# Segment softmax laid out as full 128-row blocks and normalised before its product, in a fused attention kernel on one core

### What does this kernel compute?

```python
def step(carry, seg):
    mem, z = carry
    qq, kk, vv = seg
    sigma_q = elu(qq) + 1.0
    scores = einsum('bhsk,bhtk->bhst', qq, kk) / scale
    scores = where(causal_mask, scores, -inf)
    att_dot = softmax(scores, axis=-1) @ vv
    att_mem = sigma_q @ mem / (sigma_q @ z)
    sigma_k = elu(kk) + 1.0
    delta = vv - sigma_k @ mem / (sigma_k @ z)
    mem_new = mem + einsum('bhsk,bhsv->bhkv', sigma_k, delta)
    z_new = z + sigma_k.sum(axis=-2, keepdims=True).transpose(0, 1, 3, 2)
    att = beta * att_mem + (1.0 - beta) * att_dot
    out = att.reshape(B, 64, H * 128) @ Wo
    return (mem_new, z_new), out
```

### Which lines change?

A group's probabilities stand as two full blocks of 128 rows and 128 columns: the rows of block i are two halves t, its columns two halves r, and the 64x64 block (t, r) belongs to tile 2i+t or its like by the new pairing of the batches (a tile's halves are now batches 2t and 2t+1). No zeros are stored there any more. The exponential is one instruction of 128 rows instead of two of 64. VectorE sums 256 columns a group instead of 512, takes the reciprocal, and multiplies the probabilities by it (a new instruction), after which TensorE transposes two blocks instead of four. ScalarE copies their halves into the diagonal blocks of `pt`, in two instructions of 64 rows, where zeros were written once by ScalarE at the beginning of the program (GpSimd wrote those of `pbd` before). The product with the values needs no scaling, so VectorE adds it to `fromm` in one instruction (for g of 0, a copy of two tiles and an addition of two) instead of four. The order of the products, their banks and the bodies of all engines are rearranged.

```diff
-PRODUCTS = [("k", 0), ("q", 0), ("aT", 3), ("q", 1), ("sc", 0), ("PV", 0), ("V", 0), ("Wo", 0), ("aT", 0), ("k", 1),
-            ("PV", 1), ("k", 2), ("q", 2), ("PT", 3), ("V", 1), ("sc", 1), ("sc", 2), ("k", 3), ("sk", 0), ("V", 2),
-            ("sk", 1), ("PT", 0), ("PV", 2), ("q", 3), ("PT", 1), ("aT", 1), ("V", 3), ("sk", 2), ("sc", 3),
-            ("sk", 3), ("PT", 2), ("aT", 2), ("PV", 3)]
-BANKS = [3, 0, 1, 2, 0, 3, 1, 2, 0, 3, 1, 2, 0, 3, 1, 2, 0, 3, 1, 2, 0, 3, 1, 0, 2, 3, 1, 0, 2, 3, 1, 0, 2]
+PRODUCTS = [("q", 0), ("k", 0), ("aT", 3), ("q", 1), ("PV", 0), ("sc", 0), ("V", 0), ("Wo", 0), ("aT", 0), ("k", 1),
+            ("q", 2), ("PV", 1), ("k", 2), ("k", 3), ("sc", 1), ("sc", 2), ("sk", 0), ("V", 1), ("sk", 1), ("PT", 3),
+            ("PT", 0), ("PV", 2), ("V", 2), ("q", 3), ("PT", 1), ("aT", 1), ("sk", 2), ("V", 3), ("PT", 2),
+            ("aT", 2), ("sc", 3), ("sk", 3), ("PV", 3)]
+BANKS = [1, 2, 3, 0, 1, 2, 3, 0, 1, 2, 3, 0, 1, 2, 3, 0, 1, 2, 0, 3, 1, 0, 2, 3, 1, 0, 2, 3, 0, 1, 2, 3, 0]
...
-            pool.memset(pbd, 0.0).then_inc(consts, 1)
+            pool.memset(zero[:], 0.0).then_inc(consts, 1)
...
-                w = work[n.BANK[name]]
-                for jj in range(NJ):
-                    if g == 0 and jj < 2:
-
-                        ins = dve.tensor_scalar(fromm[:, 0, jj], w[:, jj * P:(jj + 1) * P], rinv[:, m, g, jj:jj + 1],
-                                                None, ALU.mult)
-                    else:
-                        ins = dve.scalar_tensor_tensor(out=fromm[:, g % 2, jj], in0=w[:, jj * P:(jj + 1) * P],
-                                                       scalar=rinv[:, m, g, jj:jj + 1], in1=fromm[:, g % 2, jj],
-                                                       op0=ALU.mult, op1=ALU.add)
-                ins.then_inc(freed[n.BANK[name]], 1)
+                w = work[n.BANK[name]][:].rearrange("p (j c) -> p j c", j=NJ)
+                both = slice(0, NJ)
+                if g == 0:
+
+                    dve.tensor_copy(fromm[:, 0, 0:2], w[:, 0:2])
+                    both = slice(2, NJ)
+                dve.tensor_tensor(fromm[:, g % 2, both], fromm[:, g % 2, both], w[:, both],
+                                  ALU.add).then_inc(freed[n.BANK[name]], 1)
...
-                dve.wait_ge(probs_ready, n.count(B, nth))
-                dve.tensor_reduce(rowsum[:, g], pbd[:, g], AX.X, ALU.add).then_inc(sum_ready, 1)
-                dve.wait_ge(sum_ready, n.count(B, nth))
-                dve.reciprocal(rinv[:, n.par if late else 1 - n.par, g], rowsum[:, g]).then_inc(rinv_ready, 1)
+                p = pr[:, g].rearrange("p i (r c) -> p (i r) c", r=2)
+                dve.wait_ge(probs_ready, nth)
+                dve.tensor_reduce(rowsum[:, g], p, AX.X, ALU.add).then_inc(sum_ready, 1)
+                dve.wait_ge(sum_ready, nth)
+                dve.reciprocal(rinv[:, g], rowsum[:, g]).then_inc(rinv_ready, 1)
+                dve.wait_ge(rinv_ready, nth)
+                dve.tensor_tensor(p, p, rinv[:, g].unsqueeze(2).to_broadcast([P, NJ, SEG]),
+                                  ALU.mult).then_inc(probs_scaled, 1)
...
+            act.wait_ge(consts, 8)
+            act.copy(pt.rearrange("p a b j c -> p (a b j c)"), zero[:].to_broadcast([P, 2 * B * NJ * P])).then_inc(pt_zeroed, 1)
...
-                for half in range(2):
-                    o = slice(SEG * half, SEG * half + SEG)
-                    ins = act.activation(pbd[o, g, :, SEG * half:SEG * half + SEG], sm[o, g % 2], ACT.Exp,
-                                         scale=SCALE)
-                ins.then_inc(probs_ready, 1)
+                act.activation(pr[:, g].rearrange("p i c -> p (i c)"), sm[:, g % 2].rearrange("p j c -> p (j c)"),
+                               ACT.Exp, scale=SCALE).then_inc(probs_ready, 1)
...
+                for r in range(2):
+                    ins = act.copy(pt[own(r), n.par if g == B - 1 else 1 - n.par, g, :, r * SEG:(r + 1) * SEG],
+                                   work[k][own(r), 0:NJ * SEG].rearrange("p (j c) -> p j c", j=NJ))
+                ins.then_inc(freed[k], 1)
...
-                pe.wait_ge(probs_ready, n.count(B, g + 1 + B * int(g < B - 1)))
+                pe.wait_ge(probs_scaled, n.count(B, g + 1 + B * int(g < B - 1)))
                 w, done = into(n, ("PT", g))
-                for j in range(NJ):
-                    ins = pe.transpose(w[:, j * P:(j + 1) * P], pbd[:, g, j], ident[:])
-                    if g == 2 and j == 0:
+                for i in range(2):
+                    ins = pe.transpose(w[:, i * P:(i + 1) * P], pr[:, g, i], ident[:])
+                    if g == 2 and i == 0:
...
```

More of the change, by code:

```diff
@@ L102, in sandwich @@
         ones_s = sb("ones_s", [P, 1])
+        zero = sb("zero", [P, 1])
         stats = sb("stats", [P, NT, 6])
@@ L110, in sandwich @@
         rowsum = sb("rowsum", [P, B, NJ])
-        rinv = sb("rinv", [P, 2, B, NJ])
+        rinv = sb("rinv", [P, B, NJ])
         wqkv = sb("wqkv", [P, 2, 3, DC, DK])
@@ L140, in sandwich @@
         pt = carve(2, B, NJ, P)
-        pbd = carve(B, NJ, P)
+        pr = carve(B, 2, P)
         sm = carve(2, NJ, SEG)
@@ L221, in sandwich @@
         consts = sem("consts")
+        pt_zeroed = sem("pt_zeroed")
         beta_e = sem("beta_e")
@@ L242, in sandwich @@
         rinv_ready = sem("rinv_ready")
+        probs_scaled = sem("probs_scaled")
         mem_written = sems("mem_written", 2)
@@ L480, in body @@
             def body(n):
+                plus_one(n, "q", 0)
                 plus_one(n, "k", 0)
-                plus_one(n, "q", 0)
                 plus_one(n, "q", 1)
+                plus_one(n, "q", 2)
                 plus_one(n, "k", 1)
-                plus_one(n, "q", 2)
                 plus_one(n, "k", 2)
@@ L589, in combine @@
                     return
-                m = (n.par + back) % 2
                 name = ("PV", g)
@@ L594, in combine @@
                     dve.wait_ge(fromm_ready[r], n.count(NSEG - 1, 2 * g + 1 - (NSEG - 1) * back))
-                dve.wait_ge(rinv_ready, n.count(B, g + 1 - B * back))
-                w = work[n.BANK[name]]
-                for jj in range(NJ):
-                    if g == 0 and jj < 2:
-                        ins = dve.tensor_scalar(fromm[:, 0, jj], w[:, jj * P:(jj + 1) * P], rinv[:, m, g, jj:jj + 1],
-                                                None, ALU.mult)
-                    else:
-                        ins = dve.scalar_tensor_tensor(out=fromm[:, g % 2, jj], in0=w[:, jj * P:(jj + 1) * P],
-                                                       scalar=rinv[:, m, g, jj:jj + 1], in1=fromm[:, g % 2, jj],
-                                                       op0=ALU.mult, op1=ALU.add)
-                ins.then_inc(freed[n.BANK[name]], 1)
+                w = work[n.BANK[name]][:].rearrange("p (j c) -> p j c", j=NJ)
[5 more added lines that the diff above has]
+                                  ALU.add).then_inc(freed[n.BANK[name]], 1)
             def seed_z(n):
@@ L657, in row_sums @@
                     return
-                nth = g + 1 + B * (1 - late)
-                dve.wait_ge(probs_ready, n.count(B, nth))
-                dve.tensor_reduce(rowsum[:, g], pbd[:, g], AX.X, ALU.add).then_inc(sum_ready, 1)
-                dve.wait_ge(sum_ready, n.count(B, nth))
-                dve.reciprocal(rinv[:, n.par if late else 1 - n.par, g], rowsum[:, g]).then_inc(rinv_ready, 1)
+                nth = n.count(B, g + 1 + B * (1 - late))
+                p = pr[:, g].rearrange("p i (r c) -> p (i r) c", r=2)
[6 more added lines that the diff above has]
+                                  ALU.mult).then_inc(probs_scaled, 1)
             def values(n, g):
@@ L695, in body @@
                 deltas(n, 1)
[L696 to L699, removed]
+                values(n, 0)
                 sigmas(n, "k", 0)
                 deltas(n, 2)
-                values(n, 0)
+                combine(n, 0)
+                scores_shift(n, 0)
+                row_sums(n, 3)
+                row_sums(n, 0)
+                sigmas(n, "q", 0)
+                sigmas(n, "q", 1)
                 deltas(n, 3)
-                sigmas(n, "q", 1)
                 combine(n, 1)
+                sigmas(n, "q", 2)
+                deltas(n, 4)
                 sigmas(n, "k", 1)
-                row_sums(n, 0)
-                deltas(n, 4)
                 scores_shift(n, 1)
+                scores_shift(n, 2)
+                sigmas(n, "k", 2)
                 values(n, 1)
-                scores_shift(n, 2)
                 deltas(n, 5)
-                sigmas(n, "k", 2)
+                row_sums(n, 1)
                 values(n, 2)
-                row_sums(n, 1)
+                sigmas(n, "k", 3)
                 combine(n, 2)
-                sigmas(n, "q", 2)
+                row_sums(n, 2)
                 deltas(n, 6)
-                sigmas(n, "k", 3)
                 values(n, 3)
@@ L722, in body @@
                 deltas(n, 7)
```

(99 more changed lines are left out.)

### Where does the old version spend its time?

How to read it: one execution, slowest core, us unless ns; L and a number is a source line. 1 busy time by engine, 2 the same in 40 slices (tenths; PEclk the granted TensorE clock), 3 DMA queues, 4 the chain that set the end, 5 groups by cost and what they waited for, 6 DMA issues and landing times.

```text
span 1248.0 us, 20852 instructions
## 1 busy us (share of the span) xinstructions
PE 1171.0 (94%) x7444; PEld 879.1 (70%) x7444; DVE 756.7 (61%) x2122; ACT 609.8 (49%) x1479; POOL 225.1 (18%) x247
## 2 busy tenths in 40 slices
PE   5999999999999999999999999975989999997984
PEld 3677788777887788877877788775656666663543
DVE  5675766757657676576765767748521111395687
ACT  3565755757557575575665756642323333331010
POOL 4211211111111111111111111102050100261111
PEclk9999999999999999999999999998799999998997
DMA  8000000000000000000000000023921111121012
GB/s 291 13 1 14 14 1 14 14 2 14 1 13 14 1 14 1 14 14 1 14 1 14 14 1 1 1 68 116 383 83 43 47 43 38 43 79 61 0 34 67
DMA packets 44227, 50.10 MB, mean 40 GB/s; under 512 B 3448, under 2 KB 39936, under 8 KB 44000
## 3 DMA queue, kind: packets, MB, share of 16 engines
q1 hardware_dynamic: 41488, 41.57, 10.2%
q0 software_dynamic: 2640, 7.21, 1.8%
HBM read 36.45 MB, written 12.32 MB: 39 GB/s over the span
## 4 chain that ended last, share of the span: by engine, by line
PE 85%; DVE 10%; POOL 2%; issue 2%; ACT 1%; DMA 0%; POOLq 0%; DVEq 0%; ACTq 0%
PE work L1324 18%; PE work L1569 9%; PE work L1339 9%; PE work L1406 9%; PE readp L1421 8%; PE memp L1443 6%; PE memp L1588 5%; PE work L1384 5%; PE work L1362 3%; PE work L1351 2%; PE work L1372 2%; PE work L1394 2%; DVE arena L743 2%; PE memp L1703 1%; PE memp L1580 1%
## 5 line engine op out<-in xcount | busy, mean ns | idle before, releaser
L477 POOL TENSOR_TENSOR arena<-arena,ones_s 128x512 f32<-128x512 f32 x128 | 132.7, 1042 | 656.9 <-ACT arena L1052 537.4
L1324 PE MATMUL work<-arena,wqkv 128*128 128x512 f32 x512 | 246.8, 606 | 1.2 <-ACT arena L1026 0.7
L1073 ACT ACTIVATE arena<-readp,rden 64x128 f32<-64x128 f32 x448 | 137.9, 356 | 39.2 <-DVE rden L624 34.6
L1084 ACT COPY mem<-memp 128x258 f32<-128x258 f32 x224 | 72.9, 378 | 164.7 <-PE memp L1443 138.8
L1569 PE MATMUL work<-arena 128*128 (+1 forms) x312 | 141.9, 598 | 0.0
L630 DVE SCALAR_TENSOR_TENSOR delta<-readp,rden,arena 64x128 f32<-64x128 f32 x384 | 134.5, 350 | 9.6
L1324 PEld LDWEIGHTS work<-arena,wqkv 128*128 128x128 f32 x512 | 87.4, 190 | 72.5 <-issue 63.1
L1421 PEld LDWEIGHTS readp<-mem,arena 128*128 128x128 f32 x896 | 113.9, 192 | 31.3 <-issue 28.7
L624 DVE RECIPROCAL rden<-readp 128x2 f32<-128x2 f32 x224 | 38.0, 170 | 158.3 <-PE readp L1421 153.5
L1339 PE MATMUL work<-wqkv,arena 128*128 128x128 f32 x1024 | 124.9, 275 | 0.0
L811 DVE TENSOR_TENSOR arena<-arena,work 128x512 f32<-128x512 f32 x39 | 26.8, 687 | 156.5 <-ACT arena L1212 156.5
(11 more groups left out here) (164 smaller groups left out, 1654.3 us busy)
## 6 DMA issues: line engine op xcount, KB each, us to landing
arena<-in_L_ffn_w_gate_up_dram SPq DMA_DIRECT2D x8, 1024.0 KB, 14.0
arena<-in_L_ffn_w_down_dram SPq DMA_DIRECT2D x8, 512.0 KB, 12.4
arena<-rows_by_expert SPq DMA_DIRECT2D x23, 128.0 KB, 2.0
outputs_by_expert<-arena POOLq DMA_DIRECT2D x23, 128.0 KB, 2.0
arena<-in_L_attn_x_dram SPq DMA_DIRECT2D x4, 512.0 KB, 5.4
wqkv<-in_L_attn_Wq_dram SPq DMA_DIRECT2D x16, 128.0 KB, 2.2
wqkv<-in_L_attn_Wk_dram SPq DMA_DIRECT2D x16, 128.0 KB, 2.4
wqkv<-in_L_attn_Wv_dram SPq DMA_DIRECT2D x16, 128.0 KB, 2.3
```

The costliest lines, as they stand in the source:

```text
L477: pool.tensor_tensor(plus1[:, qk], raw[:, qk, g], ones_s[:].to_broadcast([P, S]), ALU.add).then_inc(plus1_done[c], 1)
L1073: ins = act.activation(fromm[o, g % 2, jj + p], readp[r][o, p, 0:DK], ACT.Copy, scale=rden[o, i % 2, b:b + 1])
L1324: ins = pe.matmul(w[:], wqkv[:, m, qk, x], xT[:, x, g], start=(x == 0), stop=(x == DC - 1))
```

### How fast was the old version?

| | |
|---|---|
| time, median of 3 runs | 1252.86 us (1250.61 to 1254.91) |
| profiled execution: its time, its span | 1249.78 us, 1248.0 us |
| TensorE busy, share of the span | 1171.0 us, 94% |
| VectorE, ScalarE, GpSimd busy | 61%, 49%, 18% |
| share of the chain that ended last: TensorE, VectorE | 85%, 10% |
| granted TensorE clock, mean | 0.976 |

### Did it help?

The edit saved 0.51% of the run time.

The changed kernel takes 1247.45 us (median of 20 runs, 1241.8 to 1251.9) against 1252.97 us (median of 20, 1250.61 to 1257.77): a ratio of 0.9949, 95% interval 0.9936 to 0.9962. It is faster, by 5.5 us instead of the 13.4 us that were forecast, and just outside the range.

The account below looks back on a forecast made before the run. TensorE was taken to bound the heads, with other engines' work free if it arrives in time. 1252.9 - 14.1 for transposes + 1 for new waits = 1239.8, rounded to 1239.5 us, range 1234 to 1247 us.

Parts of the forecast that it names:

- What bounds the heads, and what two transposes a group are worth: Heads, 100 to 800 us: TensorE always busy; 128 transposes fewer at 0.11 us each take off 14.1 us.
- the surcharge: TensorE, behind the memory's 64-row updates: 0.15 us moves to whatever follows them in the new order; counted as nothing.
- VectorE becomes lighter and the chain keeps up: VectorE in the heads: -0.44 us a group, so the chain of segments should keep up with TensorE.
- The strongest way to the other side: TensorE waits 1.5 us for scaled probabilities in 16 bodies: 24 us against 14, 1263 us; slower by over 0.3%: 0.05.
- The start: Beginning of the program: ScalarE's zeros fall where it waits anyway; a shorter GpSimd fill may save half a microsecond.
- I allow 1 us for new waits: No place named: an allowance of 1 us for new waits, added to the forecast time.

### Why was the prediction right about the transposes and wrong about the sum?

**What bounds the heads, and what two transposes a group are worth: right.** The prediction said that TensorE is busy without a gap from 100 to 800 us and that 128 transposes of 0.11 us come off, 0.88 us a head. A steady head went from 51.27 to 50.40 us. With two unused transposes a group put back, a head took 51.27 us again, so the transposes are the whole of that gain. That it agrees to 0.01 us is in part luck: the prediction counted nothing for the surcharge on the products that follow the 64-row updates and scores, and in the new order there are as many such places as before, but with the new layout in the old order there was one more of 0.13 us, and a head took 50.53 us.

**VectorE becomes lighter and the chain keeps up: right in the steady heads, with the size too large.** The multiplication took 424 ns (forecast 505), the shorter sum 413 (420), the combination 685 (688), and TensorE waited for none of them there. But VectorE's busy time went only from 34.6 to 33.8 us a head (its 472.35 and 469.84 us of 700, for heads of 51.27 and 50.40), where 0.44 us a group make 1.8. The four instructions of the old combination overlap, so that 224 of them kept VectorE busy for 63.7 us, 0.28 us each and not the 0.344 that the sum used; and the sigmas of 128x256 took 513 ns in the mean instead of 420. TensorE sets the length of a head, so this cost nothing. The strongest way to the other side, waits of 1.5 us in each body for the scaled probabilities, did not come; with the new layout run in the old order there was no such wait either.

**The start: right in its cause, but no fixed gain.** Half a microsecond was forecast for a shorter fill on GpSimd. Before, the chain up to the first projection goes through that fill (1.75 us); after, it no longer does, and the first projection came 0.68 us earlier, at 20.35 us. In a second profile of the changed kernel VectorE waited for a transfer of the input until 10.72 us, and the first projection came at 21.41 us, later than the 21.03 of before. The sum of 1239.8 us has no term for the start; the forecast of 1239.5 lies 0.3 us below it.

**"I allow 1 us for new waits": the step that failed.** The program has a body ahead of the first head (here the first body) and then one for each head (the second body is that of head 0). The term of 1 us was given no reason, and the rows that the prediction used describe steady heads. Against the old order the new one cost 8.8 us in the first two bodies, in waits and in a fall of TensorE's clock behind one of them: the term was mis-sized by about 8 us, which is what the gain fell short by (5.5 us instead of 13.4). The main cause of the small outcome is thus the rearranged order in the first two bodies, where products that stand between two dependent steps in a steady body are missing. Undoing the order and keeping the layout gave 1241.06 us, 0.9901 of before (0.9884 to 0.9917), where the whole change gave 1247.45 us, 0.9949 of before (0.9936 to 0.9962), each beside its own runs of the kernel before. With the old order the second body took 44.17 us against 48.56. The first took 32.27 us, of which 1.9 are a late rise of the clock in that profile (the first twelve matmuls of the projections took 7.32 us instead of 5.42); without these it is 30.4 us against 34.82. That makes 4.4 us each. The 0.13 us a body that the new order gains in the 14 steady bodies, 1.8 us, are small against that.

How the order does it in the second body (head 0) is seen in the profile after, on VectorE (start, us, engine, line, what, count, idle before) and behind it on TensorE, where L1406 are the transposes of the combined sums, L1348 the values' product and L1333 a projection:

```profile
64.51 0.69 DVE L673 TENSOR_TENSOR arena<-work,arena 128x512 f32<-128x512 f32 x1 [4.43 <-PE work L1348]
65.24 0.69 DVE L676 TENSOR_TENSOR arena<-work,arena 128x512 f32<-128x512 f32 x1
65.85 0.68 DVE L691 SCALAR_TENSOR_TENSOR arena<-arena 128x512 f32<-128x512 f32 x1
66.45 0.16 DVE L622 RECIPROCAL rden<-readp 128x2 f32<-128x2 f32 x1
66.64 0.73 DVE L628 SCALAR_TENSOR_TENSOR delta<-readp,rden,arena 64x128 f32<-64x128 f32 x2
...
68.34 0.42 DVE L601 COPY arena<-work 128x256 f32<-128x256 f32 x1
68.78 0.42 DVE L603 TENSOR_TENSOR arena<-arena,work 128x256 f32<-128x256 f32 x1
...
69.25 0.66 PE L1406 MATMUL work<-ident,arena 128*128 128x128 f32 x4 [3.89 <-DVE arena L603]
...
70.49 1.94 PE L1333 MATMUL work<-arena,wqkv 128*128 128x512 f32 x2
```

VectorE waits 4.43 us for the values' product, then does values 0 (L673, L676), sigma of k0 (L691) and differences 2, and only then combination 0 (L601, L603), although its product was ready at about 61.2 us and the part read from memory at 62.1. TensorE stands idle for 3.89 us, until it can transpose the combined sums. In a steady body the same order costs nothing: TensorE is busy throughout. There the output rows of the previous head lie in between, and head 0 has no previous head. That these are what covers the wait is read from the order and their length, not tested; they are this line of a steady body's chain:

```profile
416.76 7.21 PE work L1418 x32
```

The wait then costs a second time. The two matmuls of L1333 in the rows at 70.49 us take 1.94 us, where two of the same line at 36.84 us took 1.12: the granted clock had fallen.

```profile
70.70:74.10 3.40, 3.40 (x5) 1.32 (x5) 2.28 (x8) 2.46 (x8) 0.83 (x1) 0.50 0.00 0
```

In this stretch of 3.40 us the clock is 0.50, the lower of its two levels (1.2 GHz instead of 2.4), which costs 1.7 us. With combination 0, the shift of scores 0 and differences 2 put ahead of values 0, in this body alone, the body took 45.89 us and the clock stayed at 1.00. The 1.7 us that remain against the old order's 44.17 are waits of the memory's updates for differences (3.0 us instead of 1.2). In all three profiles with the wait of 3.9 us the clock fell within 1.5 us of its end, and in none of the four without it did the clock fall in these bodies. The Trainium skill ("TensorE: Matmul & The Clock Gate", Part 1: The HAM clock gate) calls the lower level the default, from which activity releases the clock; the trace agrees, in that the clock fell at the longest idle time of these bodies.

In the first body, VectorE starts with values 0, and the shift of scores 0, which frees the bank that the projection of k1 needs, comes third. TensorE waits 2.51 us for it, and 5.6 us in all against 1.05 before (34.82 us less 29.25 busy, 30.75 less 29.70). With sigma of q0 and the shift put ahead, the wait was gone and 2.9 of 4.4 us came back. The other 1.6 us are mainly waits for values and for a bank that ScalarE's exponentials free (2.8 us in that run, 1.3 with the old order); which part of the order makes them was not tested.

The profiles differ by 7.6 us and the medians by 5.5; that gap varies between executions, and it was not settled item by item. The clock goes with it: of the changed kernel's 20 runs, the six at a mean granted clock of 0.976 took 1241.8 to 1246.2 us, the profiled one among them, and the nine at 0.968 to 0.970 took 1249.3 to 1251.9. In a second profile of the changed kernel, of an execution that took 1246.94 us, the first body was the same to 0.01 us, but the clock stayed low for 6.8 us in the second, and the last head took 46.46 us instead of 43.99.

### What carries over to other kernels?

An order of work that is tuned in the steady state is also the order of the first and the last round, where some of the work that hides a latency is missing; look at those rounds in the trace by themselves, and give them an order of their own if an engine waits there. A gain a round that is right to 0.01 us does not give the total if some rounds differ: compare lengths of rounds, not only of instructions. A forecast of waits has to name the round in which they would arise.

### What was not expected of the hardware?

The first rise of the clock differs between the profiles: the first twelve projection matmuls, in the same place of the program, lasted 5.42 us in four of them and 7.32, 7.89 and 7.92 us in the others, which moves all that follows by up to 2.5 us. The 7.92 us are from the run with only the second body's order changed, which does not differ from the changed kernel up to there, and that kernel had 5.42 in both of its profiles. No kernel was profiled with both, so a variation from execution to execution is likely but not shown. An experiment's span is better read from the lengths of its stretches than from its end.

A multiplication of VectorE on 128x256 numbers, 0.42 us as a rule, took 1.11 us when an addition on GpSimd ran beside it (first VectorE, then GpSimd, in the profile after):

```profile
48.91 1.11 DVE L663 TENSOR_TENSOR arena<-arena,rinv 128x256 f32<-128x256 f32 x1
```

```profile
48.70 1.04 POOL L480 TENSOR_TENSOR arena<-arena,ones_s 128x512 f32<-128x512 f32 x1 [4.67 <-ACT arena L1058]
```

It was off the path that TensorE waited for. The same recurs in the steady bodies of the new order: one of the sigmas of 128x256 (at 431.43 us in one of them) takes 1.17 us beside an addition on GpSimd, which is how the mean of these sigmas rose from 420 to 513 ns; with the new layout in the old order it was 421. Where VectorE began first (a multiplication at 94.62 us, 0.42 us), the addition on GpSimd took 1.29 us instead of 1.04. The Trainium skill ("Advanced Engine Details and Errata", GPSIMD Details) says that GpSimd shares a read and a write interface with VectorE and conflicts with VectorE's instructions that have two inputs in SBUF; the multiplication has two, and its 0.69 us of extra time agree.
